# Image tower on one core: the step tables of a three-image software pipeline laid anew, with the gate products and the values as streams of their own

### What does this kernel compute?

```python
h = _L0_tok_ref(x, ...)                       # 16x16 patches, stride 8, + class token + positions
h = jnp.concatenate([broadcast(cls_tok), h], axis=1)
h = h + mamba(_layernorm(h), ...)
h = h + moe(_layernorm(h), ...)               # softmax route, argmax of 8, one expert of 64 units
h = h + attention(_layernorm(h), ...)         # 12 heads of 16, the diagonal scaled by 1 - temperature
h = h + tree(_layernorm(h), ...)              # 21 nodes, a path of 11
# mamba(x):
xz = xn @ w_in;  x_in, z = split(xz)          # 192 -> 2 x 384
u = silu(causal_conv4(x_in) + conv_b)
dt_i, B, C = split(u @ w_xproj)               # 24, 16, 16
delta = softplus(dt_i @ w_dt + b_dt)
R = exp(cumsum(clip(-delta * exp(A_log))));  S = cumsum(delta * B * u / R)
return x + (sum_n C_n R_n S_n + u * D) * silu(z) @ w_out
```

### What was edited?

The gate products `xz3` to `xz5` with their Silu (`zs`), and the values `v0`, `v1`, leave the y1 and y2 functions and become streams with tables of their own; so does the residual `hn` on VectorE. The convolution writes to `u`, and the Silu works in place there; before it wrote to `gated`. The image's embedding (`emb`, `xtE`) lies in the buffer of `zs` where it lay in that of `u`, so the Silu of the gate waits for `hn`. The small matrices `bdB`, `bdC` lie in a fourth row of `gated` and no longer in `xTY`. Every table has new beats. Before the loop, y2 of image 0 runs interleaved with y1 of image 1. The sums and their data types stay as they are.

```diff
-Y2_TENSOR = [(4, "x2T", ["x2T0", "x2T1"]), (5, "route", ["route"]), (14, "hotT", ["hotT"]), (15, "hid0", ["hid0"]),
-             (15, "hid1", ["hid1"]), (15, "hid2", ["hid2"]), (15, "hid3", ["hid3"]), (15, "ffn0", ["ffn0"]),
-             (15, "ffn1", ["ffn1"]), (23, "x3T", ["x3T0", "x3T1"]), (27, "q0", ["q0"]), (27, "k0", ["k0"]),
-             (27, "v0", ["v0"]), (27, "v1", ["v1"]), (27, "q1", ["q1"]), (27, "k1", ["k1"]), (44, "self", ["self"])]
...
-Y1_TENSOR = [(25, "xnT", ["xnT0", "xnT1"]), (27, "xz0", ["xz0"]), (27, "xz1", ["xz1"]), (27, "xz2", ["xz2"]),
-             (27, "xz3", ["xz3"]), (27, "xz4", ["xz4"]), (27, "xz5", ["xz5"]), (35, "proj", ["proj"]),
-             (37, "dt0", ["dt0"]), (39, "dt1", ["dt1"]), (43, "dt2", ["dt2"]), (45, "Cc", ["Cc"]), (50, "Bc", ["Bc"]),
-             (56, "B15", ["B15"]), (59, "C15", ["C15"]), (70, "tail", ["tail"]), (70, "mix0", ["mix0"]),
-             (70, "mix1", ["mix1"])]
...
-             (44, "delta2"), (45, "cum2"), (48, "g15a"), (50, "g15b"), (56, "e15a"), (57, "e15b"), (59, "e15s"),
-             (59, "e15c"), (59, "e15d"), (60, "main0a"), (60, "main0b"), (63, "main1a"), (64, "main1b"),
-             (65, "main2a"), (67, "main2b"), (69, "flag"), (70, "mix0"), (70, "mix1"), (72, "ln2")]
...
+Z_TENSOR = [(0, "pv", []), (1, "oT2", ["oT2"]), (3, "aoT", ["aoT0", "aoT1"]), (5, "att0", ["att0"]),
+            (5, "att1", ["att1"]), (27, "x4T", ["x4T0", "x4T1"]), (37, "tree", ["tree"]), (43, "coefT", ["coefT"]),
+            (44, "out0", ["out0"]), (44, "out1", ["out1"])]
...
+Y2_TENSOR = [(0, "x2T", ["x2T0", "x2T1"]), (1, "route", ["route"]), (3, "hotT", ["hotT"]), (4, "hid0", ["hid0"]),
+             (4, "hid1", ["hid1"]), (4, "hid2", ["hid2"]), (4, "hid3", ["hid3"]), (5, "ffn0", ["ffn0"]),
+             (5, "ffn1", ["ffn1"]), (11, "x3T", ["x3T0", "x3T1"]), (13, "q0", ["q0"]), (13, "k0", ["k0"]),
+             (31, "q1", ["q1"]), (31, "k1", ["k1"]), (46, "self", ["self"])]
...
+VAL_TENSOR = [(48, "v0", ["v0"]), (50, "v1", ["v1"])]
+VAL_SCALAR = [(48, "v0"), (50, "v1")]
+Y1_TENSOR = [(13, "xnT", ["xnT0", "xnT1"]), (15, "xz0", ["xz0"]), (19, "xz1", ["xz1"]), (31, "xz2", ["xz2"]),
+             (39, "proj", ["proj"]), (43, "dt0", ["dt0"]), (45, "dt1", ["dt1"]), (47, "dt2", ["dt2"]),
+             (48, "Cc", ["Cc"]), (48, "Bc", ["Bc"]), (56, "B15", ["B15"]), (61, "C15", ["C15"]),
+             (69, "tail", ["tail"]), (69, "mix0", ["mix0"]), (69, "mix1", ["mix1"])]
...
+Y1_VECTOR = [(3, "stats"), (11, "xn"), (16, "conv0_0"), (17, "conv0_1"), (19, "conv0_2"), (19, "conv0_3"),
+             (26, "conv1_0"), (27, "conv1_1"), (27, "conv1_2"), (30, "conv1_3"), (32, "conv2_0"), (34, "conv2_1"),
+             (36, "conv2_2"), (36, "conv2_3"), (43, "bd"), (45, "delta0"), (45, "cum0"), (46, "delta1"), (47, "cum1"),
+             (48, "delta2"), (48, "cum2"), (48, "g15a"), (50, "g15b"), (56, "e15a"), (57, "e15b"), (59, "e15s"),
+             (61, "e15c"), (63, "e15d"), (63, "main0a"), (64, "main0b"), (64, "main1a"), (64, "main1b"),
+             (65, "main2a"), (65, "main2b"), (67, "flag"), (69, "mix0"), (69, "mix1"), (71, "ln2")]
+GATE_TENSOR = [(63, "xz3", ["xz3"]), (64, "xz4", ["xz4"]), (64, "xz5", ["xz5"])]
+GATE_SCALAR = [(63, "z0"), (64, "z1"), (64, "z2")]
+RES_VECTOR = [(43, "hn")]
 
 
 SLOTS = 3
...
-        emb = inner[:, 0:NT * D].rearrange("p (j d) -> p j d", j=NT)
-        xtE = inner[:, NT * D:2 * NT * D].rearrange("p (j d) -> p j d", j=NT)
+        emb = inner[:, 3 * T2:3 * T2 + NT * D].rearrange("p (j d) -> p j d", j=NT)
+        xtE = inner[:, 3 * T2 + NT * D:3 * T2 + 2 * NT * D].rearrange("p (j d) -> p j d", j=NT)
         xi = dl
         qkf = gated[0:KD, :, 0:T2]
         parts = decays[0:KD, :, :].rearrange("p a t -> p (a t)").bitcast(BF16).rearrange("p (w i m t) -> p w i m t", w=2, i=3, m=2)
         prod = BC[0:KD, :, :]
         g15 = xtY[:, :, :].rearrange("p j d -> p (j d)")[:, 0:ND * NG * LS]
-        bdB = xTY[:, 0, 0:NG * LS]
-        bdC = xTY[:, 1, 0:NG * LS]
+        bdB = gated[0:KD, ND, 0:NG * LS]
+        bdC = gated[0:KD, ND, NG * LS:2 * NG * LS]
 
 
         xins = [big[0:NY, k * 24 * IMG:(k + 1) * 24 * IMG].rearrange("y (c w) -> y c w", w=IMG) for k in range(2)]
                 for m in range(ND):
+                    g.wait_ge(pv.free(f"xz{ND + m}"), pv.freed(f"xz{ND + m}"))
+                    g.sem_inc(waits_apart, 1)
                     g.wait_ge(main_ready, at(n, "main_ready", m + 1))
                     g.tensor_tensor(gated[:, m, 0:T2], gated[:, m, 0:T2], zs[:, m, :], ALU.mult).then_inc(gate_ready, 1)
...
             assert rstd(0, 2, linked(y2_pool_links, "y2_pool_links", 0)) == COUNTS["y2_pool_links"]
-            next_values(FIRST, 0)
+            second = linked(y1_pool_links, "y1_pool_links", 1)
+            y1_head(1, second)
+            next_values(LEADIN, 0)
             copy_values(0)
             copy_values(1)
-            second = linked(y1_pool_links, "y1_pool_links", 1)
-            y1_head(1, second)
             y1_rest(1, View(LEADIN, 0), second)
             with g.Fori(0, B) as i:
                 g.wait_ge(ao_ready, at(i, "ao_ready", 1))
...
-                    a.activation(u[:, m, :], gated[:, m, 0:T2], ACT.Silu).then_inc(u_ready, 1)
+                    a.activation(u[:, m, :], u[:, m, :], ACT.Silu).then_inc(u_ready, 1)
...
+            def gate_scalar(n, pv):
+
+                for m in range(ND):
+                    yield f"z{m}"
+                    job = f"xz{ND + m}"
+                    if m == 0:
+                        a.wait_ge(h_ready, at(n, "h_ready", 1))
+                        a.sem_inc(waits_apart, 1)
+                    a.wait_ge(pv.full(job), pv.filled(job))
+                    a.activation(halves(zs[:, m, :]), pv.wide(job), ACT.Silu).then_inc(pv.free(job), 1)
+
...
-            straight(y1_scalar(0, View(FIRST, 0)))
-            straight(y2_scalar(0, View(FIRST, 0)))
+            pv = View(FIRST, 0)
+            through(Beats(y1_scalar(0, pv), Y1_SCALAR), Beats(gate_scalar(0, pv), GATE_SCALAR))
             pv = View(LEADIN, 0)
-            beat = in_step(Beats(y1_scalar(1, pv), Y1_SCALAR))
+            beat = in_step(Beats(y2_scalar(0, pv), Y2_SCALAR), Beats(values_scalar(0, pv), VAL_SCALAR),
+                           Beats(y1_scalar(1, pv), Y1_SCALAR), Beats(gate_scalar(1, pv), GATE_SCALAR))
...
-                    yc = gated[:, m, 0:T2]
+                    yc = u[:, m, :]
...
                 yield "bd"
+                if pv.places is not FIRST:
+                    v.wait_ge(split_ready, at(n, "split_ready", 0))
+                    v.sem_inc(waits_apart, 1)
                 taken("proj")
...
+            def residual_vector(n, pv):
+
+                yield "hn"
+                v.wait_ge(emb_rstd, at(n, "emb_rstd", 1))
+                v.sem_inc(waits_apart, 1)
+                if pv.places is not FIRST:
+                    v.wait_ge(h_out, at(n, "h_out", 0))
+                    v.sem_inc(waits_apart, 1)
+                    v.wait_ge(x3_ready, at(n, "x3_ready", 0))
+                    v.sem_inc(waits_apart, 1)
+                for j in range(NT):
+                    ins = v.tensor_scalar(hY[:, j, :], emb[:, j, :], ers[:, 4, j:j + 1], ers[:, 5, j:j + 1],
+                                          ALU.mult, ALU.subtract)
+                ins.then_inc(h_ready, 1)
 
...
+            def gate_tensor(n, pv):
+
+                for m in range(ND, 2 * ND):
+                    yield f"xz{m}"
+                    if m == ND:
+                        both_taken(pv, "xnT")
+                    feature_major(pv, f"xz{m}", 128, [(w_in[:, k, 128 * m:128 * m + 128], xTE[:, k, :]) for k in range(2)])
+
+            def values_tensor(n, pv):
+
+                for q, (j0, nj) in enumerate(HALVES):
+                    yield f"v{q}"
+                    if q == 0:
+                        both_taken(pv, "x3T")
+                    token_major(pv, f"v{q}", j0, nj, [(xTY[:, k, :], w_qkv[:, k, 2 * D:3 * D]) for k in range(2)])
 
...
```

More of the change, by code:

```diff
@@ L83, in m_jobs @@
     return jobs
[L86 to L91, removed]
@@ new lines @@
+Z_SCALAR = [(3, "aoT"), (27, "x4T"), (38, "gelu"), (43, "coefT")]
+Z_VECTOR = [(0, "take"), (1, "heads_a"), (1, "heads_b"), (5, "att0"), (5, "att1"), (13, "ln4"), (37, "tree"),
+            (42, "coef"), (44, "out")]
+Y2_TENSOR = [(0, "x2T", ["x2T0", "x2T1"]), (1, "route", ["route"]), (3, "hotT", ["hotT"]), (4, "hid0", ["hid0"]),
[3 rows of a table added]
+Y2_SCALAR = [(0, "x2T"), (2, "rexp"), (3, "hotT"), (4, "gelu0"), (4, "gelu1"), (4, "gelu2"), (4, "gelu3"), (11, "x3T"),
+             (13, "q0"), (13, "k0"), (19, "parts0"), (31, "q1"), (31, "k1"), (42, "parts1")]
@@ new lines @@
+Y2_VECTOR = [(1, "route"), (2, "hot"), (5, "res0"), (5, "res1"), (8, "ln3"), (13, "prod0"), (17, "restq0"),
+             (18, "restk0"), (22, "lastq0"), (24, "lastk0"), (38, "prod1"), (39, "restq1"), (40, "restk1"),
+             (42, "lastq1"), (42, "lastk1"), (46, "self")]
```

(61 more changed lines are left out.)

4 lines of the change are left out of this document (removed), and 2 rows, old and new, of the table Y1_VECTOR.

### Where does the old version spend its time?

How to read it: one execution, slowest core, us unless ns; L and a number is a source line. 1 busy time by engine, 2 the same in 40 slices (tenths; PEclk the granted TensorE clock), 3 DMA queues, 4 the chain that set the end, 5 groups by cost and what they waited for, 6 DMA issues and landing times.

```text
span 8935.3 us, 127925 instructions
## 1 busy us (share of the span) xinstructions
PE 7607.9 (85%) x44631; PEld 4612.2 (52%) x44631; DVE 5626.0 (63%) x10828; ACT 3859.3 (43%) x5008; POOL 1109.2 (12%) x951
## 2 busy tenths in 40 slices
PE   7995788888888888888888888888888888888887
PEld 6993444445554444444445545444444555454444
DVE  1003666666666766676666666666766666666666
ACT  0001344444444444444454444444444454444444
POOL 2221111111001111111111011111111000111111
PEclk9885788989888888888889888888888898888888
DMA  3330111111111110111111111101111111111011
GB/s 83 91 92 17 29 32 34 34 27 32 34 27 34 34 34 22 32 34 34 28 33 32 34 27 34 34 22 32 34 34 27 31 34 34 27 34 34 22 32 34
DMA packets 259478, 315.36 MB, mean 35 GB/s; under 512 B 32657, under 2 KB 246906, under 8 KB 258852
## 3 DMA queue, kind: packets, MB, share of 16 engines
q1 hardware_dynamic: 258852, 306.76, 14.8%
HBM read 193.24 MB, written 131.91 MB: 36 GB/s over the span
## 4 chain that ended last, share of the span: by engine, by line
PE 57%; DVE 16%; issue 9%; ACT 9%; DMA 2%; SPq 0%; DVEq 0%; ACTq 0%; POOL 0%; PEldq 0%; POOLq 0%
PE PS L1700 18%; PE PS L1931 12%; PE PS L1709 8%; PE PS L1876 6%; ACT big L1208 3%; DVE smax L1629 3%; PE PS L1723 2%; PE PS L1797 2%; DVE decays L1304 2%; PE PS L1934 2%; DVE decays L1303 1%; DMA scr_shift<-shiftT 1%; PE PS L1855 1%; PE PS L1811 1%; DVE s L1345 1%
## 5 line engine op out<-in xcount | busy, mean ns | idle before, releaser
L1931 PE MATMUL PS<-big 96*128 96x366 bf16 (+3 forms) x9284 | 2449.9, 367 | 810.8 <-DVE smax L1629 283.3
L1208 ACT ACTIVATE big<-PS 128x732 f32<-128x732 f32 (+1 forms) x2304 | 1781.9, 778 | 2726.2 <-PE PS L1934 2053.1
L1629 DVE TENSOR_REDUCE smax<-PS 128x1 f32<-128x732 f32 (+1 forms) x2338 | 2115.4, 915 | 1055.2 <-PE PS L1934 572.2
L1931 PEld LDWEIGHTS PS<-big 96*128 96x128 bf16 (+3 forms) x9284 | 899.6, 113 | 2141.8 <-issue 709.0
L1934 PE MATMUL PS<-negbig,identb 128*128 128x128 bf16 (+4 forms) x5416 | 1242.5, 230 | 0.0
L1876 PE MATMUL PS<-big,V 128*17 128x366 f32 (+1 forms) x9248 | 1100.8, 556 | 21.9 <-PEq L761 21.5
L1934 PEld LDWEIGHTS PS<-negbig,identb 128*128 128x128 bf16 (+1 forms) x5416 | 613.3, 113 | 233.6 <-issue 111.6
L1700 PE MATMUL PS<-xTE,w_in 96*128 96x366 f32 x1632 | 513.3, 474 | 1.9 <-ACT xTE L1040 1.9
L1470 DVE SCALAR_TENSOR_TENSOR hY<-PS,best,hY 128x192 f32<-128x192 f32 x198 | 70.4, 411 | 555.6 <-PE PS L1709 555.6
L1700 PEld LDWEIGHTS PS<-xTE,w_in 96*128 96x128 f32 x1632 | 311.8, 191 | 198.7 <-issue 7.8
L1700 PE MATMUL PS<-xTY,w 96*128 96x366 f32 x1056 | 402.5, 505 | 1.0 <-ACT hotT L1119 1.0
(11 more groups left out here) (262 smaller groups left out, 10825.6 us busy)
## 6 DMA issues: line engine op xcount, KB each, us to landing
big<-scr_qk SPq DMA_DIRECT2D x1188, 91.5 KB, 3.5
scr_qk<-decays SPq DMA_DIRECT2D x132, 411.8 KB, 4.5
big<-in_x SPq DMA_DIRECT2D x34, 588.0 KB
scr_h<-hY SPq DMA_DIRECT2D x33, 576.0 KB, 2.8
hX<-scr_h SPq DMA_DIRECT2D x32, 576.0 KB, 3.8
scr_emb<-scr_tok SPq DMA_DIRECT2D x32, 546.8 KB
inner<-scr_emb SPq DMA_DIRECT2D x34, 480.0 KB
out<-hX SPq DMA_DIRECT2D x33, 480.0 KB
```

The lines of the kernel that those rows point to most:

```text
L1208: a.activation(halves(PT[0:w, GH * (n % 2) + hh, :]), pv.wide(job, w), ACT.Exp).then_inc(pv.free(job), 1)
L1629: v.tensor_reduce(smax[0:w, hd, j:j + 1], pv.wide(job, w), AX.XY, ALU.max).then_inc(pv.free(job), 1)
L1931: ins = t.matmul(pv.slot(job)[0:w, c, 0:CW], lhsT=left[0:n_rows, 128 * j:128 * j + w], rhs=right[0:n_rows, c0:c0 + CW], start=True, stop=l ...
```

### How long did it take before?

| | |
|---|---|
| median of 3 runs | 8901.43 us (8889.05 to 8936.03) |
| the profiled execution | 8937.3 us, span 8935.3 us |
| TensorE (PE) busy, matmuls | 7607.9 us, 85% |
| VectorE (DVE) busy | 5626.0 us, 63% |
| ScalarE (ACT) busy | 3859.3 us, 43% |
| GpSimd (POOL) busy | 1109.2 us, 12% |
| chain that ended last | PE 57%, DVE 16%, issue 9%, ACT 9%, DMA 2% |
| mean granted clock of TensorE | 0.863 |

### Did it help?

New time over old: 0.9448, so faster.

The changed kernel takes 8426.8 us (median of 4 runs, 8417.97 to 8446.32) against 8905.61 us for the kernel before (median of 4, 8889.05 to 8936.03): ratio 0.9448, interval 0.9424 to 0.9471.

A forecast was written before the change was run, and what follows sets the result against it. TensorE and VectorE were taken to limit each turn of about 245 us alternately; about 5 us a turn, 160 us over 32 turns, plus 50 us before the loop: 8901 - 160 - 50, about 8690 us, range 8480 to 8890.

The forecast's parts named there:

- That two engines set the turn in alternation: Loop turn of about 245 us: TensorE full near 4060 us, VectorE busy 14.36 of 15 us near 4180 us.
- The place of the gate products: Beats 63 and 64: 7.5 us of gate products land beside VectorE's chain, 3 to 4 us a turn hidden.
- The spread convolution: Taps spread over beats 16 to 36 instead of 27: 1 to 2 us more of 11 us of TensorE waits a turn.
- The values: Value products, 4.1 us, move out of the crowded first half of the turn; no separate saving was stated.
- The clock: Beats 63 and 64: at the low granted clock, 0.61 near 4180 us, gate products cost more than 7.5 us.
- The overlapped first images: Before the loop: y2 of image 0, at half clock, interleaved with y1 of image 1 gives back about 50 us.
- The feared way to the slower side: Beats 0 to 5: TensorE waits for each link, 8 us a turn exposed, about 8950 us; slower by over 0.5%: 0.16.

### Why was the prediction wrong?

The forecast was 8690 us, not below 8480; the change took 8426.8 us against 8905.6. A turn was to gain about 5 us and gained 14.9.

**The main cause.** The change gains 14.9 us in each of 32 turns, 478 of the 491 us between the two profiled spans, because work of TensorE and work of VectorE that had stood in bunches was laid beside each other, beat by beat. What shows it are single parts moved in the changed kernel. With VectorE's twelve convolution taps bunched at beats 31 and 32 (27 and 28 in the kernel before), a turn costs 11.4 us more (8806.34 us in all); with the gate products, their Silu and the residual at beat 31, 8.8 us (8726.57 us); with the values at 31, 6.3 us (8647.47 us); with the end of VectorE's scan chain at its old beats, 59 to 67, 5.6 us (8620.52 us). That is 32.1 us for parts of a gain of 14.9 us, so they don't add up, and none of them is a share of the gain. On top of the old beats the late gate gained nothing (247.7 us a turn against 246.8), and the whole new second half cost 4.3 us (251.1): these parts pay only together.

**That two engines set the turn in alternation: right.** Beats 24 to 36 took 59.5 us with TensorE busy 57.6; beats 60 to 66 took 22.1 us with VectorE busy 21.3.

**The place of the gate products, counted at 3 to 4 us a turn: right in mechanism, but less than half of the 8.8 us in the changed kernel, and nothing came of it on the old beats.** The prediction allowed them only the idle time that TensorE had in that stretch of the kernel before. But VectorE's chain was packed into the same beats. With the gate there or not, beats 60 to 66 last 27.1 or 27.5 us, so all of their work is hidden, and the stretch they left is 8.3 us shorter. With all other pieces on the old beats the receiving stretch grew by 4.8 us and the leaving one shrank by 3.2 us only.

**The spread convolution, counted at 1 to 2 us a turn: this is the step that failed most.** It was priced as a share of 11 us of TensorE's waits, those for row maxima and for the scan chain. The first did not even fall (251.2 us over about 31 turns before, 287.1 us after); the second fell from 86.0 to 5.7 us, so the two together fell by 1.4 us a turn, while TensorE's idle time fell by 8.6. Waits that the prediction had not counted went too: before the same score matmuls 84.3 us for ScalarE's `gated`, 54.7 us for a transfer (`scr_shift`) and 89.4 us of issue. The taps should have been priced as VectorE work standing in a bunch. Bunched again, they cost 11.4 us: 6.1 us of TensorE's idle time, of which 4.9 us are one wait for a PSUM slot that VectorE frees only after eight taps, and 5.4 us of busy time at a lower clock.

**The values: counted as moved, with no term of their own.** Moved back to beat 31 they cost 6.3 us a turn. 4.0 us are TensorE's work back in a full stretch. The rest, net, stands from beat 36 on. What the trace suggests for it, without a run that parts it, is GpSimd: it copies the values ahead of its products for the scans, so with early values the first of them starts 18 us sooner (139.6 us into the turn against 157.7), and they run beside VectorE's small products, which then take 1331 ns in place of 520.

**The clock: a cost for the gate in the prediction, but no term for a gain.** 6.3 of the 14.9 us a turn are busy time of TensorE, 212.3 to 206.0 us, at a mean granted clock of 0.905 against 0.875 (1.00 is 2.4 GHz, 0.50 is 1.2 GHz). The stretch beside VectorE's last scans shows it: with TensorE busy 13.5 of 22.1 us the kernel before was granted 0.58 there, and the changed one, busy 19.2 of 27.1 us, 0.83. The Trainium skill, in "TensorE: Matmul & The Clock Gate", Part 1, says that "the default state is throttled, and activity releases the throttle"; these two agree with it. But the busy time of the stretch is not all that counts: with the gate products moved out again TensorE was busy 12.5 of 27.5 us, less than in the kernel before, and yet it was granted 0.68.

**The overlapped first images, counted at 50 us: 10.7 us at most.** The loop's first exponential moved from 1042.6 to 1031.9 us, and 2.8 us of that lie ahead of these two streams, as the patch embedding ended sooner (683.5 against 686.3 us). The two streams are merged by their beats, and y2 of image 0 has its experts at beats 4 and 5 while y1 of image 1 begins on TensorE at beat 13. So nothing stands beside them: 25.28 us for the hidden layer, the same as before the change, with a granted clock of 0.55 from 850 to 900 us. Later, a transfer of the split q and k appears in the chain. The overlap itself can give more: with the same merging and all old beats the first exponential came at 1021.4 us, 338 us behind the end of the embedding, where the changed kernel took 348 us and the kernel before 356.

**The feared way to the slower side, routing and experts one after the other in beats 0 to 5: didn't happen.** TensorE idles 1.3 us of the 52.8 us of beats 0 to 12.

**What stays open.** How much of the first half's gain belongs to the early z and y2 and how much to the early convolution was not parted beyond the 11.4 us above. Nor was the splitting of q and k on VectorE, ten pieces and about 9 us a turn, moved by itself; it stood at beat 27 with the taps and now lies between beats 13 and 42, so it may hold as much as they do. Old z and y2 beats with the new early front of y1 were not run; by the order of the program they would block, as GpSimd takes the deviation of y2 before that of y1, and VectorE would have the front of y1 ahead of the moments of y2. If so, the early y2 is at least the condition for spreading the taps.

### What carries over to other kernels?

In a hand-made pipeline whose engines work in order over few PSUM slots, price a piece of work by which engine is full in the beats that it leaves and in those that it enters. A move pays only where the other engine's bunch stands at the same beats and the bunch at the old place goes too. Look in particular for the step that frees a slot: here 4.9 us a turn hung on eight taps standing ahead of one. Undoing one part in the finished kernel and doing it alone in the old one answer two questions (8.8 us and nothing, here), and a schedule should be judged as a whole. Look also at an engine that seems idle: its fixed order can hold back or let loose work that collides with another.

### What did the runs show of the hardware?

- VectorE and GpSimd stretched each other. In the kernel with the values at beat 31, where GpSimd's 128x732 products ran at the same time, VectorE's product of 128x360 took 1331 ns in the mean, in the changed kernel 520 ns; in the same way the scan of 128x1080 with two f32 inputs rose from 2397 to 3333 ns, a strided copy of 128x45 from 403 to 793 ns, and GpSimd's product from 1738 to 2393 ns. Scans with one bf16 input were not slowed themselves (1.68 us for 128x732, 2.39 us for 128x1080), while the products of GpSimd that overlapped them took 3.16 and 4.05 us. The Trainium skill, in "GPSIMD Engine Reference", Key points, says that GpSimd shares its SBUF interfaces with VectorE and contends with instructions that have two SBUF inputs or run in a two-port mode. The products and the f32 scan agree; of the bf16 scans, which have two inputs as well, only GpSimd's side does. Which mode the copy ran in, no run here shows.
- Idle time of TensorE is paid a second time, in the clock. The bunched convolution added 6.1 us of idle time to a turn, and 5.4 us in the same matmuls at a lower clock: 4.2 us of them in the stretch of the wait itself, beats 30 to 36 (15.5 to 19.7 us busy, mean clock 1.00 to 0.81). Nearly half of the loss is not in the waits at all.
